# Hybrid attention, node network and scan on one core: phases that are entered through pipelined norms, an earlier load and a split stack

## The chip, the cores and the metric

The kernel runs on one core of one Trainium2 chip. The metric is the device time of one execution in microseconds (us); where several runs were made, their median. The profile shows one execution in more detail.

## What is computed

The input `x` is 4 x 1024 x 128 (float32). Four residual steps follow each other, each on the normalised `x`:

```python
x = x + attn_a(layernorm(x))   # 16 heads of 8, unit length q and k, softmax over 1024 keys, projection
x = x + ffn(layernorm(x))      # 6 nodes, each an 8-head attention over 1024 tokens, then a layer norm
x = x + attn_b(layernorm(x))   # selective scan: 32 states, softplus(delta), a recurrence along 1024 tokens
x = x + ffn(layernorm(x))      # the same six nodes again
```

In the nodes, q, k and v are products of earlier nodes with folded weights, and each node is `act_w * mha + q`.

## The kernel before

`build` calls one phase after another, and an all-engine barrier (in `Phase.release`) stands between two of them: `fold_weights`, `project_first`, `attention("first")`, `between("enter_ffn1")`, `attention("ffn1")`, `between("enter_scan")`, `selective_scan`, `between("enter_ffn2")`, `attention("ffn2")`, `between("leave")`.

**Attention.** The phase first has 8 units (a batch with half of the heads), the two ffn phases 24 units each (a node with a batch). A unit is 32 steps. In a step TensorE computes the exact scores of four 128x512 tiles (`pe_score`, L617), ScalarE takes their exponent (`act_exp`, L721), and TensorE multiplies the probabilities with v two steps later (`pe_pv`, L627). Beside them run 128 rounds per unit, four a step: a round is a rough score (`pe_round`, L600) of which VectorE takes the row maximum (`dve_round`, L847). Rounds run LEAD = 13 steps ahead, so those of the next unit begin in step 19. After 32 rounds POOL splits the maximum into three bf16 parts, TensorE turns it (`pe_turn_max`, L578), ScalarE copies it to `max_rows`, and SP moves that into the stack of q (`sp_max`, L979). The turns stand at steps 4, 12, 20 and 28, and each is wanted by the first score of a group of 8 steps (steps 8, 16, 24 and the next unit's 0).

q and k are held as three bf16 parts each, stacked in 4 + 2 blocks of rows of `q_stack` and `k_stack` (each in two buffers). The four main blocks are all that a round reads; the scores read the other two as well. For each of q and k this takes 12 DMAs of 128 KB (`sp_stack`, L971), issued by SP. Rounds of a new unit waited for all 24 DMAs. SP's program in a unit of phase first was, in order: load of the next unit, context of group 3, maximum 1, reciprocal, stack k, stack q, maximum 2, context of group 0 (`sp_ctx`: one DMA of the denominators `den` and four of `oT`), and so on. VectorE waits for `den` of group 0 behind the rounds of step 16 (`dve_recip`, L858), and its program goes on behind that wait.

**Start of an attention phase.** VectorE (and POOL for the other buffer) fills constants first, and SP's loads wait for the first of them (`sp_load(sp, 0, 0, (s.const, 1))`). VectorE splits k, then q; SP stacks both; TensorE then runs the 52 rounds that lie ahead of step 0, and only then turns the first maximum.

**Between.** 8 groups of 512 tokens, in a loop with registers, one buffer each. A group adds the normalised node (where the phase follows the nodes), takes the norm of `x`, turns it by TensorE, copies it (L1280). For the scan it also projects it; ScalarE takes Abs, Exp and Ln of delta in each group (L1286, L1288, L1290) and VectorE adds to softplus (L1244); POOL splits b and c.

## Time and profile before

| | |
|---|---|
| median of 3 runs | 6307.44 us (6303.20 to 6307.76) |
| the profiled execution | 6312.05 us |
| its span | 6310.1 us |
| TensorE, VectorE, ScalarE, POOL busy | 90%, 83%, 69%, 23% of the span |
| granted TensorE clock, mean | 0.953 of full speed |
| phase first with its start | about 161 to 971 us |
| ffn1, ffn2 | about 1005 to 3300 and 3958 to 6253 us |

The span runs from the first to the last instruction of the profiled execution. The shares of busy time are averages over phases with different limits, so what an edit is worth has to be read where it stands.

### The profile page before, as it was taken

Reading aid. Unit: us, or ns where it says so; the run is one execution under the profiler, and the core shown is the slowest. Engines: PE = TensorE matmul, PEld = TensorE weight load, DVE = VectorE, ACT = ScalarE, POOL = GpSimd, SP = SyncE. Lnnn points to the kernel's source line nnn. Section 1 sums busy time; section 2 is a strip of 40 time slices with the busy share of each in tenths; the row PEclk is TensorE's granted clock in tenths of the full one; section 3 lists DMA queues with packets and bytes.
Section 4 is the critical chain, followed back from the end, with each engine's and each line's share of the span. In section 5 each row is a group of like instructions: output and inputs, shape, how many; then the busy total and the mean of one; then the engine's idle time right before and its main releaser. Section 6 shows DMA issues by size and latency. Waiting matters only on the chain. (4 is left out here: it accounts for less than half of the span.)

```text
span 6310.1 us, 106443 instructions
## 1 busy us (share of the span) xinstructions
PE 5690.0 (90%) x40132; PEld 1743.5 (28%) x40132; DVE 5244.1 (83%) x8871; ACT 4382.2 (69%) x5129; POOL 1422.3 (23%) x1634
## 2 busy tenths in 40 slices
PE   4699994999999999999984787699999999999996
PEld 4122221222222222222221222122222222222221
DVE  4789875988888888888856999688888888888885
ACT  2377771777777777777764565377777777777774
POOL 0122111122122112212202875121222122122210
PEclk8799995999999999999996999799999999999997
DMA  3443322443344344344410000433443443344341
GB/s 126 66 74 64 55 45 59 87 88 63 84 91 71 73 91 90 62 82 91 72 39 21 0 1 7 88 64 80 90 75 71 90 91 64 81 90 80 68 78 48
DMA packets 260641, 435.35 MB, mean 69 GB/s; under 512 B 80304, under 2 KB 101936, under 8 KB 259120
## 3 DMA queue, kind: packets, MB, share of 16 engines
q1 hardware_dynamic: 260144, 428.70, 34.5%
q8 instruction: 314, 5.14, 0.4%
q14 instruction: 183, 1.50, 0.1%
HBM read 168.96 MB, written 47.86 MB: 34 GB/s over the span
## 5 line engine op out<-in xcount | busy, mean ns | idle before, releaser
L847 DVE TENSOR_REDUCE ffn_half_max<-banks 128x1 f32<-128x512 f32 x6144 | 3799.6, 681 | 583.1 <-PE banks L600 556.2
L721 ACT ACTIVATE ffn_probs<-banks 128x1024 f32<-128x1024 f32 x3072 | 2977.4, 1021 | 700.7 <-PE banks L617 679.1
L617 PE MATMUL banks<-ffn_q_stack,ffn_k_stack 64*128 64x512 bf16 (+1 forms) x12288 | 2435.0, 379 | 42.3 <-DMA ffn_q_stack<-ffn_max_rows 11.1
L600 PE MATMUL banks<-ffn_k_stack,ffn_q_stack 64*128 64x512 bf16 x6144 | 2155.9, 386 | 63.6 <-DMA ffn_q_stack<-ffn_q_parts 57.3
L627 PE MATMUL banks<-ffn_probs,ffn_v 128*32 128x512 f32 x12288 | 1635.6, 605 | 0.0
L617 PEld LDWEIGHTS banks<-ffn_q_stack,ffn_k_stack 64*128 64x128 bf16 (+1 forms) x12288 | 728.7, 94 | 1544.4 <-ACT ffn_probs L721 1048.7
L600 PEld LDWEIGHTS banks<-ffn_k_stack,ffn_q_stack 64*128 64x128 bf16 x6144 | 572.0, 94 | 933.5 <-DVE ffn_half_max L847 687.1
L847 DVE TENSOR_REDUCE first_half_max<-banks 128x1 f32<-128x512 f32 x1024 | 634.5, 682 | 93.7 <-PE banks L600 91.0
L824 POOL CAST ffn_max_parts<-ffn_negmax 128x16 bf16<-128x16 f32 x192 | 38.0, 198 | 2795.0 <-DVE ffn_negmax L852 2751.9
L721 ACT ACTIVATE first_probs<-banks 128x1024 f32<-128x1024 f32 x512 | 497.8, 1021 | 159.3 <-PE banks L617 157.0
L617 PE MATMUL banks<-first_q_stack,first_k_stack 64*128 64x512 bf16 (+1 forms) x2048 | 410.3, 387 | 34.9 <-DMA first_q_stack<-first_max_rows 24.9
L600 PE MATMUL banks<-first_k_stack,first_q_stack 64*128 64x512 bf16 x1024 | 372.2, 401 | 57.3 <-DMA first_q_stack<-first_q_parts 55.8
L627 PEld LDWEIGHTS banks<-ffn_probs,ffn_v 128*32 128x32 f32 x12288 | 242.0, 108 | 368.5 <-issue 366.7
L1531 POOL TENSOR_TENSOR scan_hc<-scan_hs,scan_c_sb 128x1024 f32<-128x1024 f32 x128 | 301.2, 2354 | 126.8 <-DVE scan_hs L1498 126.7
L1498 DVE TENSOR_TENSOR_SCAN scan_hs<-banks,scan_bu 128x1024 f32<-128x1024 f32 x128 | 293.2, 2290 | 24.2 <-POOL scan_hc L1531 20.6
L912 POOL TENSOR_TENSOR ffn_oT<-ffn_oT,ffn_rspread 128x512 f32<-128x512 f32 x96 | 122.4, 1275 | 810.6 <-DMA ffn_rspread<-reciprocals 572.1
L627 PE MATMUL banks<-first_probs,first_v 128*32 128x512 f32 x2048 | 276.5, 613 | 0.0
L1397 PE MATMUL banks<-scan_hc,ident 128*128 128x512 f32 x512 | 264.6, 601 | 5.1 <-POOL scan_hc L1531 3.2
L1444 ACT ACTIVATE banks<-scan_in_delta,scan_nega 128x1024 f32<-128x1024 f32 x128 | 143.1, 1118 | 112.0 <-DVE scan_hs L1498 107.9
L617 PEld LDWEIGHTS banks<-first_q_stack,first_k_stack 64*128 64x128 bf16 (+1 forms) x2048 | 123.9, 95 | 291.9 <-ACT first_probs L721 199.6
L1453 ACT ACTIVATE scan_c_sb<-banks 128x512 f32<-128x512 f32 x256 | 138.9, 595 | 83.4 <-PE banks L1377 68.4
L754 ACT ACTIVATE ffn_max_rows<-banks 12x512 bf16<-12x512 f32 x192 | 112.6, 586 | 119.0 <-PE banks L578 119.0
(227 smaller groups left out, 3772.3 us busy)
## 6 DMA issues: line engine op xcount, KB each, us to landing
ffn_k_stack<-ffn_k_parts SPq DMA_DIRECT2D x576, 128.0 KB
ffn_q_stack<-ffn_q_parts SPq DMA_DIRECT2D x576, 128.0 KB, 9.5
ffn_xk<-node_values SPq DMA_DIRECT2D x48, 512.0 KB, 4.5
ffn_xq<-node_values SPq DMA_DIRECT2D x48, 512.0 KB, 5.7
ffn_xv<-node_values SPq DMA_DIRECT2D x48, 512.0 KB, 7.3
ffn_oT<-ffn_ctx_sb SPq DMA_DIRECT2D x768, 32.0 KB, 2.3
ffn_xr<-node_values SPq DMA_DIRECT2D x48, 512.0 KB, 4.2
ffn_rspread<-reciprocals SPq DMA_DIRECT2D x192, 128.0 KB
```

The lines of the kernel that those rows point to most:

```text
L600: nc.tensor.matmul(a_bank(key), qs[pa][rows, 4 * b + pair, qb * P:(qb + 1) * P], ks[pa][rows, 4 * b + pair, half * HALF:(half + 1) * HALF] ...
L617: return nc.tensor.matmul(out[:, b, :], ks[p][rows, at, kb * P:(kb + 1) * P], qs[p][rows, at, (g % 2) * HALF:(g % 2 + 1) * HALF], start=ma ...
L627: mm = nc.tensor.matmul(banks[32 * j:32 * j + 32, PV_BANK, :], vs[p][:, kb, (g // 2) * 4 + j, :], probs[:, (4 * step + j) % RING, :], star ...
L721: nc.scalar.activation(probs[:, at:at + 2, :], b_banks(key), ACT.Exp).then_inc(s.b_taken, 1)
L754: nc.scalar.activation(max_rows[:, :], b_banks(key)[0:12, 0, :], ACT.Copy).then_inc(s.b_taken, 1)
L847: nc.vector.tensor_reduce(half_max[:, g % 2, r % 2, (r % 8) // 2, b, r // 8:r // 8 + 1], a_bank(key), AX.X, ALU.max, negate=True).then_inc ...
L912: nc.gpsimd.tensor_tensor(oT[:, cols], oT[:, cols], rspread[:, cols], ALU.mult).then_inc(s.normed, 1)
L1397: mm = nc.tensor.matmul(banks[:, y_bank + half, :], ident[:, :], hc[g % 4][:, half * HALF:(half + 1) * HALF], start=(n == 0), stop=(n == N ...
L1444: nc.scalar.activation(decay[g % 2], scan["delta"][:, b * S:(b + 1) * S], ACT.Exp, scale=nega[:, n:n + 1]).then_inc(decay_ready, 1)
L1453: nc.scalar.activation(c_sb[g % 2][:, half * HALF:(half + 1) * HALF], banks[:, bc_bank + half, :], ACT.Copy).then_inc(c_out, 1)
L1498: nc.vector.tensor_tensor_scan(hs[g % 2][:, :], decay[g % 2], bu[g % 2][:, :], 0.0, ALU.mult, ALU.add).then_inc(h_ready, 1)
L1531: nc.gpsimd.tensor_tensor(hc[g % 4][:, :], hs[g % 2][:, :], c_sb[g % 2][:, :], ALU.mult).then_inc(hc_ready, 1)
```

## The change

It has four parts. **Between** is written out without a loop: two buffers for each tile, all loads of the nodes at the start, the stages of neighbouring groups interleaved; the norm of `x` is applied by ScalarE (Identity with scale and bias), the layer norm's gain and bias of the nodes are applied in 8 scalar_tensor_tensor of 128x128 on VectorE and one addition on POOL in place of 4 + 3 operations on VectorE; in enter_scan, Exp and Ln are taken once at the end over all tokens. **Start**: loads wait for nothing; the rows of ones are moved by DMA from a small tile in place of four memsets; first two parts of k and of q are split first, SP issues the 8 main DMAs of k, ScalarE's queue the 8 of q, SP the remaining 4 + 4; rounds wait for the main ones alone (`k_main`, `q_main`), the first score for the rest. **Two rounds of rounds**: the first maximum is turned after 44 of the 52 rounds. **Phase first**: in each unit the stack of q is issued behind maximum 2.

```diff
+FIRST_MAX = 44
...
+        self.q_main, self.k_main = s("q_main"), s("k_main")
...
             if a == 0 and b == 1:
-                pe.wait_ge(s.q_stacked, cnt(ua, 192, 192))
-                pe.wait_ge(s.k_stacked, cnt(ua, 192, 192))
+                pe.wait_ge(s.q_main, cnt(ua, 128, 128))
+                pe.wait_ge(s.k_main, cnt(ua, 128, 128))
...
+                    if step == 0 and i == 0:
+                        pe.wait_ge(s.q_stacked, cnt(u, 64, 64))
+                        pe.wait_ge(s.k_stacked, cnt(u, 64, 64))
...
-            for key in ra.ahead:
+            for key in ra.ahead[:FIRST_MAX]:
                 wait(pe, s.a_taken, ra.count_ahead(key) - 3)
                 pe_round(pe, 0, 0, key)
...
             pe_turn_max(pe, b_banks(("max", 0)), 0, 0).then_inc(s.b_filled, 1)
+            for key in ra.ahead[FIRST_MAX:]:
+                wait(pe, s.a_taken, ra.count_ahead(key) - 3)
+                pe_round(pe, 0, 0, key)
...
+        def stack_row(eng, p, parts, stack, part_of, j, b, stacked):
+            row, at = 64 * b + PART_ROW[j], 4 * (b if j < 4 else 1 - b)
+            eng.dma_start(stack[p][row:row + DH, at:at + 4, :], parts[64 * b:64 * b + 64, part_of[j], :]
+                          ).then_inc(stacked, 16)
...
+            act.wait_ge(s.step, 6)
+            stack_main(act, 0, q_parts, qs, Q_PART, s.q_main)
...
-            split_k(dve, nc.vector, 0, 0, (s.b_taken, rb.count_ahead(("k", 0))) if ffn else (s.loaded, load_count))
-            split_q(dve, nc.vector, 0, 1, (s.b_taken, rb.count_ahead(("qh", 0))) if ffn else (s.loaded, load_count))
+            split_first(dve, kf[:, :], rest[:, :], k_part,
+                        (s.b_taken, rb.count_ahead(("k", 0))) if ffn else (s.loaded, load_count), 0)
+            split_first(dve, qf[:, :], rspread[:, :], q_part,
+                        (s.b_taken, rb.count_ahead(("qh", 0))) if ffn else (s.loaded, load_count), 3)
+            dve.wait_ge(s.step, 6)
+            rest_first(rest[:, :], k_part, s.k_split)
+            rest_first(rspread[:, :], q_part, s.q_split)
...
-                sp_stack(sp, n, 1 - p, k_parts, ks, K_PART, s.k_split, s.k_stacked)
-                sp_stack(sp, n, 1 - p, q_parts, qs, Q_PART, s.q_split, s.q_stacked)
+                sp_stack_k(sp, n, 1 - p)
+            if nxt and ffn:
+                sp_stack_q(sp, n, 1 - p)
             sp_max(sp, u, p, 2, rb.count(u, kind, ("max", 2)))
+            if nxt and not ffn:
+                sp_stack_q(sp, n, 1 - p)
...
-            sp_load(sp, 0, 0, (s.const, 1))
-            sp.wait_ge(s.const, constants)
+            sp_load(sp, 0, 0, None)
+            sp.wait_ge(s.const, 1)
+            for p in range(2):
+                for b in range(2):
+                    row, at = 64 * b + SHIFT_ROW, 4 * (1 - b)
+                    sp.dma_start(ks[p][row:row + 3, at:at + 4, :], ones[:, None, :].to_broadcast([3, 4, S])
+                                 ).then_inc(s.ones_moved, 16)
+            sp.wait_ge(s.step, 3)
+            stack_main(sp, 0, k_parts, ks, K_PART, s.k_main)
...
+                def normalise(j):
+                    act.wait_ge(x_ln.shift_ready, j + 1)
+                    wait(act, xT_done, j - 1)
+                    for t in range(4):
+                        op = nc.scalar.activation(xn[j % 2][:, t, :], xres[:, 4 * j + t, :], ACT.Identity,
+                                                  scale=x_ln.rdev[j % 2][:, t:t + 1], bias=x_ln.shift[j % 2][:, t:t + 1])
+                    op.then_inc(x_normed, 1)
...
-                        nc.scalar.activation(emag[:, :], mag[:, :], ACT.Exp, scale=-1.0).then_inc(emag_ready, 1)
-                        act.wait_ge(emag_ready, j + 1)
-                        nc.scalar.activation(log1p[:, :], emag[:, :], ACT.Ln, bias=ones[:, :]).then_inc(log_ready, 1)
...
+                    for b in range(B):
+                        nc.scalar.activation(mag[:, b, :], mag[:, b, :], ACT.Exp, scale=-1.0).then_inc(emag_ready, 1)
```

SP's program in unit 0 of phase first, from the load of unit 1 to the first reciprocal. Before:

```order
L1020 DMA first_v<-first_v 128x2048
L979 DMA first_q_stack<-first_max_rows 3x2x512 x2
L971 DMA first_k_stack<-first_k_parts 16x4x1024 x12
L971 DMA first_q_stack<-first_q_parts 16x4x1024 x12
L979 DMA first_q_stack<-first_max_rows 3x2x512 x2
L986 DMA first_den<-first_ctx_sb 64x1x32
L988 DMA first_oT<-first_ctx_sb 16x512 x4
L994 DMA reciprocals<-first_rden 64x32
```

Of the change:

```order
L1070 DMA first_v<-first_v 128x2048
L1026 DMA first_q_stack<-first_max_rows 3x2x512 x2
L813 DMA first_k_stack<-first_k_parts 16x4x1024 x12
L1026 DMA first_q_stack<-first_max_rows 3x2x512 x2
L813 DMA first_q_stack<-first_q_parts 16x4x1024 x12
L1033 DMA first_den<-first_ctx_sb 64x1x32
L1035 DMA first_oT<-first_ctx_sb 16x512 x4
L1041 DMA reciprocals<-first_rden 64x32
```

The 12 DMAs of q stood ahead of maximum 2 and now stand behind it, still ahead of `den` and `oT`. Units 1 to 6 have the same order.

VectorE's program in the same phase, from the split to the second reciprocal. Of the change:

```order
L848 CAST first_q_parts<-first_q_heads 128x1024
L850 TENSOR_TENSOR first_rspread<-first_q_heads,first_q_parts 128x1024
L852 CAST first_q_parts<-first_rspread 128x1024
L855 TENSOR_TENSOR first_k_parts<-first_rest,first_k_parts 128x1024
L855 TENSOR_TENSOR first_q_parts<-first_rspread,first_q_parts 128x1024
L937 CAST first_ident<-ident 128x128
...
L892 TENSOR_REDUCE first_half_max<-banks 128x1 x24
L903 RECIPROCAL first_rden<-first_den 64x32
L892 TENSOR_REDUCE first_half_max<-banks 128x1 x8
```

The third parts now come behind both first pairs. The reciprocal of group 0 stands where it stood: behind the rounds of step 16 and ahead of those of step 17.

TensorE's program at the start of phase first, from its rounds to the first scores of step 0. Before:

```order
L600 MATMUL banks<-first_k_stack,first_q_stack 128x512 x52
L578 MATMUL banks<-first_ident,first_max_parts 12x128 x4
L617 MATMUL banks<-first_q_stack,first_k_stack 128x512
L600 MATMUL banks<-first_k_stack,first_q_stack 128x512
L617 MATMUL banks<-first_q_stack,first_k_stack 128x512 x2
```

Of the change:

```order
L603 MATMUL banks<-first_k_stack,first_q_stack 128x512 x44
L581 MATMUL banks<-first_ident,first_max_parts 12x128 x4
L603 MATMUL banks<-first_k_stack,first_q_stack 128x512 x8
L620 MATMUL banks<-first_q_stack,first_k_stack 128x512
L603 MATMUL banks<-first_k_stack,first_q_stack 128x512
```

Eight rounds now stand between the turn of the first maximum and the first score.

## Rows read from the trace of the kernel before

**Rows 1.** The page of the kernel before: its span.

```profile
span 6310.1 us, 106443 instructions
```

**Rows 2.** Timeline, start of phase first. Columns: start us, us, engine, line, op.

```profile
161.13 0.35 SPq L1070 DMA_DIRECT2D first_wp<-wp_dram  x1
168.31 0.35 SPq L1018 DMA_DIRECT2D first_k_heads<-first_qk  x1
177.07 0.69 DVE L824 CAST first_k_parts<-first_k_heads 128x1024 bf16<-128x1024 f32 x1
181.16 7.73 SPq L971 DMA_DIRECT2D first_k_stack<-first_k_parts  x12
208.51 1.03 PE L600 MATMUL banks<-first_k_stack,first_q_stack 64*128 64x512 bf16 x3 [55.81 <-DMA first_q_stack<-first_q_parts]
```

**Rows 3.** DMA issues (last: us to landing) and windows (clock, DMA share, GB/s), same start.

```profile
first_v<-first_v SPq DMA_DIRECT2D x1, 1024.0 KB, 5.6
204.00:206.00 2.00, 0.00 (x0) 0.00 (x0) 0.00 (x0) 0.00 (x0) 0.00 (x0) 0.50 1.06 121
```

**Rows 4.** Timeline, start of phase ffn1.

```profile
1004.71 3.54 DVE L878 CAST ffn_ident<-ident 128x128 bf16<-128x128 f32 x1 [4.87 <-PEq L95]
1008.34 0.33 SPq L1011 DMA_DIRECT2D ffn_w<-folded_weights  x1
```

**Rows 5.** Timeline, first maximum of ffn1 and first score after it.

```profile
1084.48 1.63 SPq L979 DMA_DIRECT2D ffn_q_stack<-ffn_max_rows  x2
1087.42 0.58 PE L617 MATMUL banks<-ffn_q_stack,ffn_k_stack 64*128 64x512 bf16 x1 [3.59 <-DMA ffn_q_stack<-ffn_max_rows]
```

**Rows 6.** Timeline, unit 1 of first, steps 12 to 16.

```profile
365.13 0.59 ACT L754 ACTIVATE first_max_rows<-banks 12x512 bf16<-12x512 f32 x1
366.65 1.53 SPq L979 DMA_DIRECT2D first_q_stack<-first_max_rows  x2
375.51 0.58 PE L617 MATMUL banks<-first_q_stack,first_k_stack 64*128 64x512 bf16 x1 [2.73 <-DMA first_q_stack<-first_max_rows]
```

**Rows 7.** One tile (first_k_stack), unit 1: issues (ns, first and last start), landing.

```profile
L971 SPq DMA_DIRECT2D first_k_stack<-first_k_parts x12: 590/600/1716, 349.3 to 357.6; - x12
DMA to landing us min/median/max: 3.4/5.3/7.4
```

**Rows 8.** Windows, unit 1 just after the stall: busy us, granted clock, DMA.

```profile
376.00:378.00 2.00, 2.00 (x12) 0.59 (x8) 1.71 (x3) 0.99 (x1) 0.00 (x0) 0.50 0.00 0
```

**Rows 9.** Timeline, the turns of the maxima in units 0 and 6 of first.

```profile
277.37 0.39 PE L578 MATMUL banks<-first_ident,first_max_parts 128*12 128x128 bf16 x4
299.68 0.39 PE L578 MATMUL banks<-first_ident,first_max_parts 128*12 128x128 bf16 x4
320.25 0.39 PE L578 MATMUL banks<-first_ident,first_max_parts 128*12 128x128 bf16 x4
817.80 0.39 PE L578 MATMUL banks<-first_ident,first_max_parts 128*12 128x128 bf16 x4
843.26 0.39 PE L578 MATMUL banks<-first_ident,first_max_parts 128*12 128x128 bf16 x4
```

**Rows 10.** Timeline, first DMA of enter_scan and first DMA of the scan.

```profile
3303.22 0.35 SPq L1132 DMA_DIRECT2D enter_scan_gb<-ln_gb_dram  x1
3434.72 0.35 SPq L1366 DMA_DIRECT2D scan_cols<-scan_cols_dram  x1
```

**Rows 11.** Timeline, the last group of leave on VectorE.

```profile
6301.05 0.88 DVE L181 BATCH_NORM_STATS2 leave_node_ln_stats<-banks 128x6 f32<-128x128 f32 x4
6303.11 1.37 DVE L202 TENSOR_SCALAR leave_y<-banks,leave_node_ln_mean_var,leave_node_ln_rdev 128x128 f32<-128x128 f32 x4
6306.10 0.69 DVE L1239 TENSOR_TENSOR xres<-xres,leave_yb 128x512 f32 x1 [0.17 <-DVE leave_yb L1236]
```

**Rows 12.** Groups by line: table loads of enter_scan, turned copies of enter_ffn.

```profile
L1288 ACT ACT_TABLE_LOAD x8 | 10.3, 1283 | 0.1
L1280 ACT ACTIVATE enter_ffn_xT<-banks 128x512 f32<-128x512 f32 x16 | 9.6, 597 | 43.1 <-PE banks L1194 43.1
```

More of the change, by code:

```diff
@@ L1149, in group @@
-                def group(j, first=False, last=False):
-                    cols = bass.ds((j % 2) * HALF, HALF)
-                    if add_node and not last:
-                        load(j + 1)
+                    for j in range(NG):
+                        sp.dma_start(nt[:, j, :], nodes[NODES * B + j // 2][:, (j % 2) * HALF:(j % 2 + 1) * HALF]
+                                     ).then_inc(loaded[j], 16)
+                        if j == 0:
+                            sp.dma_start(gb[:, :, :], ln_gb).then_inc(const, 16)
+                            if scan:
+                                sp.dma_start(w_in[:, :], scan["w_in"]).then_inc(w_loaded, 16)
@@ L1158, in group @@
-                        sp.dma_start(out_dram.rearrange("(t p) d -> p t d", p=P)[:, bass.ds(4 * j, 4), :],
-                                     xres[:, bass.ds(4 * j, 4), :]).then_inc(stored, 16)
-                    if scan and not first:
-                        stack(j - 1)
-                if add_node:
-                    load(0)
-                group(0, first=True)
-                with loop(nc, sp, 1, NG - 1) as j:
-                    group(j)
-                group(NG - 1, last=True)
@@ L1188, in group, with turn_node @@
-                def group(j, last=False):
-                    if add_node and not last:
-                        turn_node(j + 1)
+                def turn_node(j):
+                    pe.wait_ge(loaded[j], 16)
+                    wait(pe, scaled_ready, j - 1)
+                    for t in range(4):
+                        mm = nc.tensor.transpose(banks[:, node_bank[j % 2], t * P:(t + 1) * P],
+                                                 nt[:, j, t * P:(t + 1) * P], ident[:, :])
+                    mm.then_inc(turned, 1)
@@ L1261, in _, with node_tiles @@
-                if add_node:
-                    add(0)
-                group(0, first=True)
-                with loop(nc, dve, 1, NG - 1) as j:
-                    group(j)
-                group(NG - 1, last=True)
+                    nc.vector.memset(ones[:, :], 1.0).then_inc(ones_ready, 1)
+                    nc.vector.memset(scan["u"][:, :, 0:D_CONV - 1], 0.0).then_inc(ones_ready, 1)
+                def node_tiles(j):
+                    return lambda t: banks[:, node_bank[j % 2], t * P:(t + 1) * P]
@@ new lines, in _ @@
+                if x_ln:
+                    x_variance(0)
+                for j in range(NG):
+                    more = j + 1 < NG
+                    if add_node and more:
+                        node_variance(j + 1)
+                    if x_ln:
+                        if not add_node and more:
+                            x_variance(j + 1)
+                        x_scale(j)
+                        if add_node and more:
+                            add(j + 1)
+                            x_variance(j + 1)
+                    else:
+                        add(j)
@@ L1300, in _ @@
                 if add_node:
                     node_ln.root(nc, act, 0)
-                group(0)
-                with loop(nc, act, 1, NG - 1) as j:
-                    group(j)
-                group(NG - 1, last=True)
-            if scan:
+                if x_ln:
+                    x_ln.root(nc, act, 0)
+                for j in range(NG):
+                    more = j + 1 < NG
+                    if add_node and more:
+                        node_ln.root(nc, act, j + 1)
+                    if x_ln:
+                        if not add_node and more:
+                            x_ln.root(nc, act, j + 1)
+                        normalise(j)
+                        if scan and j > 0:
+                            take(j - 1)
+                        if add_node and more:
+                            x_ln.root(nc, act, j + 1)
+                        copy_turned(j)
@@ L1328, in selective_scan @@
+                    add_beta(0)
+                    add_beta(1)
+                    for j in range(NG):
+                        if j + 2 < NG:
+                            add_beta(j + 2)
+                        if scan:
+                            split(j)
 def selective_scan(nc, banks, xres, ident, scan, cols_dram, w_out_dram, pick_dram):
```

394 lines of the change are left out of this document (226 added, 168 removed).

## The prediction

> **What bounds the kernel now.** I began with the span, 6310.1 us [rows 1]; the execution took 6312.05 us, 1.95 more, and stands 4.6 us above the median of 6307.44. TensorE is busy for 90% of it, so only places where TensorE waits can give time back. I went through the timeline at each start, at each phase between and along the units of phase first, looking for TensorE rows with idle time ahead of them. The steady units of ffn1 and ffn2 show no wait on the stacks, and the change leaves their order alone; I count nothing there. What remains is four sorts of places.
>
> *Starts.* In phase first TensorE's first round stands at 208.51 behind a wait for the last stack of q, 31.4 us after VectorE began to split k at 177.07 [rows 2]. SP issues twelve stack DMAs in 7.73 us [rows 2], so 24 take some 15.4 us to issue; but they take 27.3 us from 181.16 to the first round. In that stretch the DMA engines are full (share 1.06) at 121 GB/s [rows 3]: a stack DMA of 128 KB is 1.08 us of data. The data are the limit, not the issue.
>
> *The first maximum.* In ffn1 the two DMAs of `max_rows` start at 1084.48 and the first score at 1087.42, after 3.59 us of idle time put down to them [rows 5]. So an undisturbed maximum row takes 2.94 us, with ScalarE's copy of 0.59 [rows 6] ahead of it.
>
> *Units of phase first.* SP issues the maximum of group 2 at 366.65 and the first score that needs it runs at 375.51 [rows 6], 8.9 us later in place of 2.94: it is queued behind the 24 stack DMAs, the first twelve issued from 349.3 to 357.6 with landings up to 7.4 us [rows 7]. TensorE loses 2.73 us there [rows 6], and after it the granted clock is 0.50 [rows 8]. The turns of the maxima give the whole loss: eight undisturbed steps take 20.57 us (299.68 to 320.25), the disturbed eight 22.31 us in unit 0 (277.37 to 299.68) and 25.46 in unit 6 [rows 9], between 24 and 27 in those between; over seven units 33.4 us above seven times 20.57.
>
> *Between.* enter_scan lasts 131.5 us [rows 10], the last group of leave 5.7 us on VectorE [rows 11].
>
> **Early loads.** In first the loads come at 168.31, 7.2 us after `wp` at 161.13 [rows 2]. The change issues them at once: v, the last, about 163.3, and it lands 5.6 us later [rows 3], at 168.9 in place of where the split now starts, 177.07: 8.2 us. In ffn1 the load stands at 1008.34 behind a cast that began at 1004.71 [rows 4]: 3.6 us, and as much in ffn2. Sum 15.4 us.
>
> **Split stack.** Let t be the start of the split of k. SP can issue k's main DMAs from t + 4.5, ScalarE's queue q's from t + 7.3. With 1.05 us of data for each DMA there are two readings. If the two queues share the DMA engines equally, the SP queue has 2.7 DMAs done at t + 7.3, then both go on in pairs; k's main ones end first, and SP's eight remaining DMAs take half of the rate while q's last ones run: 18 to 19 of 24 DMAs are past when q's main ones are. That is t + 25.0 with 1.7 us of landing. If all DMAs are served as they were issued, it is t + 26.2. I take 25.6 against 31.4: 5.8 us a phase, **17.4 us** for three. The bounds are 1.2 us a phase (all 24 pass first, only without the pause between the splits) and 9.2 us (only the 16 main ones run ahead).
>
> The trace shows the full share [rows 3], which speaks against a gain from issuing by a second engine. The Trainium skill, "DMA: Bandwidth & Descriptors", in "Issuing engines are not separate DMA queues", states the same of any kernel: several issuing engines save only the issue time. The same page, "Queues, rings and completion order", has each DMA engine serve its queues in turn; that is the first reading and would give 6.4 us a phase, against 5.2 by the second. So what the split gives comes from eight fewer DMAs that are waited for, not from ScalarE's queue.
>
> **First maximum after 44 rounds.** Eight rounds of about 0.6 us (4.8 us) now cover the copy and the DMA, 3.5 us. The 3.59 us of idle time [rows 5] go, in each of three phases: **10.8 us**; bounds 0 and 3.6 each. What hides the chain is those eight rounds; without them it is 3.6 us again.
>
> **Between.** *enter_scan:* three table loads a group go (1283 ns each [rows 12], 3.85 us), and so does the row from norm to softplus of one group after the other. With two buffers a group costs what its busiest engine does. VectorE: two norms with four statistics of 0.88 us in all [rows 11], eight operations on 128x128 at 1.37/4 = 0.34 us, one of 128x512 at 0.69 [rows 11], and about 1.3 us of small ones: 6.5 us. TensorE comes to about 7 at the half clock that it has in such phases; I take 6.8. Eight groups are 54.4 us, the first group's way in is about 5, and Exp, Ln and the softplus over all tokens behind the last group about 25: 84.5 us for 131.5, say **46 us**, range 40 to 52. *leave:* the group of 5.7 us falls to 4.4 (0.88, eight of 0.34, 0.7 of small ones): **9.5 us** over the groups. *enter_ffn1 and enter_ffn2:* their turned copies wait 43.1 us in 16 groups for TensorE, 2.7 us each [rows 12], with 0.6 us of own work: the chain of one group, not an engine. Overlapped groups would be near 2.9 us in place of 3.4, and a longer way in takes some back: 2 us each, **4 us**, range 0 to 12 in both.
>
> **The stack of q behind maximum 2 in phase first.** This removes the 33.4 us above: maximum 2 then stands behind twelve DMAs alone, which are through by then (357.6 + 7.4 = 365.0 [rows 7], and it is issued at 366.65). But what is late next is `den` of group 0. Call S the start of step 16, 7.0 us after the issue of maximum 2. SP issues q's twelve from S - 5.4; at the rate of k's in that place (349.3 to 365.0 for twelve, 1.3 us each [rows 7]) they have landed at S + 10.1. `den` is issued behind them, about S + 3, and lands at about S + 10.4, as the maximum rows of before did 8.9 us after their issue behind full queues [rows 6]. VectorE's reciprocal stands behind the four rounds of step 16, S + 2.8, and all its rounds behind it wait: 7.6 us. TensorE fills the free banks and stops at the last round of step 17, which would stand at S + 4.3 and now stands at S + 11.4: 7.1 us. The clock then falls to half, as it did after a stall of 2.73 us [rows 8]; the losses of before were about 2 us larger than their stalls. That is 9.1 us in each of seven units, 64 us against the 33.4 that go: **30 us lost**. q's main DMAs land at S + 5.3, before step 19 at S + 7.7 wants them; no stall is counted there. The stall in a unit may be 0 (`den` through early, as with only a few small packets in each queue) or 10.
>
> **The sum.** 15.4 + 17.4 + 10.8 + 46 + 9.5 + 4 = 103.1 us given, 30 lost: 73.1. The span falls to 6237.0, the execution to 6239.0, and a median that stands 4.6 us below it is **6234.3 us**.
>
> **Rivals.**
> A. *The wait for `den` is hidden.* For it: `den` is tiny, four rounds stand ahead of the reciprocal, and queues that serve a small DMA between big ones would land it early. Against it: the maximum rows, as small, took 8.9 us behind the same DMAs [rows 6]. Then only the 33.4 us show, less what q's late stack costs: 6171 us; halfway, 6200.
> B. *The starts don't give what I count.* If rounds must in effect see all 24 DMAs pass (their common rate [rows 3] decides), the three phases give 1.2 us each in place of 5.8: 13.8 us less, 6248.
> C. *Slower.* The new stall at step 17 leaves TensorE at half its clock [rows 8] and the unit never recovers before the next stall; eight steps that take 20.57 us [rows 9] at full clock would take several us more each time. It decides from the point where a unit loses 103/7 = 14.7 us net; with 15 us more in each than counted, the sum is +105 us: 6339. Against it: before, the eight steps behind a stall of the same sort were back at 20.57 us.
>
> **Chances.** My forecast 0.65 (own range 6215 to 6255, from the bounds of enter_scan, the starts and 2 us a unit), A with its halfway case 0.23, B 0.09, C 0.03. The range 6172 to 6258 takes in A's and B's times and leaves out less than 2 in 10. Within 0.2% (12.6 us, about what a measurement of this kernel can tell from no change) I see only an accident of C: 0.02. Faster 0.95, slower 0.03.
>
> **What would show it.** Right: in the profile after, the first round of first about 14 us earlier and 25.6 us behind the split; no idle time of TensorE at the first score; the scan's first DMA some 85 us behind enter_scan's; in units 0 to 6 of first a wait of VectorE's reciprocal for `den` of some 7 us and a stall of TensorE's rounds in step 17, with none at step 16. Wrong: no such wait (A), a start still 30 us behind the split (B), or a granted clock of 0.5 over more than the few us behind each stall (C). A stall of another kind in the ffn units, where I count nothing, would break the sum altogether.

## The result, and the profile after

The changed kernel takes 6252.46 us (median of 3 runs, 6245.77 to 6255.34) against 6307.44 us: a ratio of 0.9907, 95% interval [0.9894, 0.9921], 55 us faster. The forecast was 6234.3 us, so the gain is 18 us smaller than forecast. Of these, 4.6 us are only the step from the profiled execution to the median: the changed kernel's profiled execution is itself the median run, where that of before stood 4.6 us above its own. The span, which does not have this step in it, fell by 59.4 us, for a forecast of 73.1, from 6310.1 [rows 1] to the 6250.7 of this page:

```profile
span 6250.7 us, 105739 instructions
```

**Starts.** Timeline at the start of phase first, changed kernel:

```profile
162.82 0.42 SPq L1070 DMA_DIRECT2D first_v<-first_v  x1
168.61 0.69 DVE L848 CAST first_k_parts<-first_k_heads 128x1024 bf16<-128x1024 f32 x1 [2.35 <-DMA first_v<-first_v]
196.03 1.03 PE L603 MATMUL banks<-first_k_stack,first_q_stack 64*128 64x512 bf16 x3 [43.80 <-DMA first_q_stack<-first_q_parts]
226.79 0.63 PE L620 MATMUL banks<-first_q_stack,first_k_stack 64*128 64x512 bf16 x1
```

They answer to [rows 2, 5]: the split starts 8.5 us earlier, the first round stands 27.4 us behind it (31.4 before), and the first score has no idle time ahead of it and follows 30.8 us after the first round. In the ffn phases the round follows the split after 26.6 and 26.3 us, and the score follows the round after 30.8 us in both.

**A unit of first.** Timeline around step 16 of unit 0:

```profile
263.25 7.67 SPq L813 DMA_DIRECT2D first_q_stack<-first_q_parts  x12
270.96 0.64 SPq L1033 DMA_DIRECT2D first_den<-first_ctx_sb  x1
271.65 3.29 SPq L1035 DMA_DIRECT2D first_oT<-first_ctx_sb  x4
277.99 0.34 DVE L903 RECIPROCAL first_rden<-first_den 64x32 f32<-64x32 f32 x1 [6.42 <-DMA first_den<-first_ctx_sb]
278.94 0.60 PE L603 MATMUL banks<-first_k_stack,first_q_stack 64*128 64x512 bf16 x1 [6.53 <-DVE first_half_max L892]
```

This is the forecast chain in three rows: `den` is issued behind q's stack, VectorE's reciprocal waits 6.42 us for it, and TensorE's round waits 6.53 us for VectorE. The stall stands in each of the seven units, at 6.1 to 6.9 us. Behind it the granted clock is 0.50, as in the window just after:

```profile
279.00:281.00 2.00, 2.00 (x10) 0.24 (x10) 1.67 (x3) 1.02 (x1) 0.00 (x0) 0.50 0.04 8
```

The turns of maxima 2 and 3 of unit 1, 26.20 us apart before (the first two rows) and 28.8 here (20.57 undisturbed [rows 9]):

```profile
364.71 0.39 PE L578 MATMUL banks<-first_ident,first_max_parts 128*12 128x128 bf16 x4
390.91 0.39 PE L578 MATMUL banks<-first_ident,first_max_parts 128*12 128x128 bf16 x4
355.28 0.39 PE L581 MATMUL banks<-first_ident,first_max_parts 128*12 128x128 bf16 x4
384.08 0.39 PE L581 MATMUL banks<-first_ident,first_max_parts 128*12 128x128 bf16 x4
```

**Between.** The first DMA of enter_scan and the first of the scan, in the changed kernel (85.4 us apart for the 131.5 of [rows 10]), and a group of enter_ffn1 on ScalarE and TensorE:

```profile
3307.56 0.33 SPq L1241 DMA_DIRECT2D enter_scan_nt<-node_values  x1
3392.96 0.34 SPq L1500 DMA_DIRECT2D scan_cols<-scan_cols_dram  x1
```

```profile
993.80 1.64 ACT L1379 ACTIVATE enter_ffn_xn<-xres,enter_ffn_x_ln_shift,enter_ffn_x_ln_rdev 128x128 f32<-128x128 f32 x4
995.49 1.11 PE L1289 MATMUL banks<-ident,enter_ffn_xn 128*128 128x128 f32 x4 [2.31 <-ACT enter_ffn_xn L1379]
996.64 0.60 ACT L1387 ACTIVATE enter_ffn_xT<-banks 128x512 f32<-128x512 f32 x1 [1.20 <-PE banks L1289]
997.23 1.64 ACT L1379 ACTIVATE enter_ffn_xn<-xres,enter_ffn_x_ln_shift,enter_ffn_x_ln_rdev 128x128 f32<-128x128 f32 x4
```

One group follows the other after 3.43 us (993.80 to 997.23), no faster than the 3.41 of before. The buffers are double, but ScalarE normalises a group (1.64), waits for TensorE's turn of the same group (1.20) and copies it (0.60), in a row.

The whole span by parts, from the two traces (us; a minus is time given back; a part begins with the first operation of its phase, table loads aside):

| part | forecast | measured |
|---|---|---|
| up to the split, three phases | -15.4 | -13.3 |
| split to first round, three phases | -17.4 | -14.0 |
| first round to first score, three phases | -10.8 | -12.7 |
| units of first | +30 | +27.6 |
| enter_scan | -46 | -46.2 |
| leave | -9.5 | -9.3 |
| enter_ffn1 and enter_ffn2 | -4 | +3.6 |
| bodies of ffn1, ffn2 and scan, not touched | 0 | +4.9 |
| sum | -73.1 | -59.4 |

### The profile page after: what moved, and what is told of

It reads as the page before. It is cut to its first block and busy times, and to the rows that moved or that the text cites. A ratio compares the mean times of both kernels' runs of the same rounds, so it can differ in the third digit from the quotient of the medians.

```text
span 6250.7 us, 105739 instructions
## 1 busy us (share of the span) xinstructions
PE 5692.6 (91%) x40132; PEld 1741.0 (28%) x40132; DVE 5175.0 (83%) x8804; ACT 4395.9 (70%) x5204; POOL 1421.2 (23%) x1644
```

## Experiments

All but e10 start from the changed kernel. The kernel before ran beside each of them; ratios are to it, and its median was 6310 to 6313 us there. The same part of a kernel varies by 2 to 3 us from one trace to the next (the scan with enter_ffn2 behind it takes 525.1 or 527.5 us in kernels that share this code, a load at a start varies by 2 us), so differences of a few microseconds are read from the part that was edited and not from the total. No edit changes what is computed.

| kernel | median us | ratio, 95% interval |
|---|---|---|
| e1 q's stack ahead of maximum 2 again | 6217.09 | 0.9854 [0.9837, 0.9870] |
| e2 den ahead of q's stack | 6236.98 | 0.9886 [0.9869, 0.9902] |
| e3 reciprocals later | 6237.55 | 0.9889 [0.9873, 0.9906] |
| e4 one queue, main first | 6235.95 | 0.9886 [0.9869, 0.9902] |
| e5 den and oT ahead of q's stack | 6200.78 | 0.9824 [0.9811, 0.9838] |
| e6 rest behind the context | 6188.83 | 0.9802 [0.9789, 0.9816] |
| e7 copy one group late | 6226.69 | 0.9864 [0.9849, 0.9879] |
| e8 maximum after 52 | 6257.12 | 0.9912 [0.9897, 0.9927] |
| e9 changed kernel again | 6249.76 | 0.9899 [0.9884, 0.9914] |
| e10 before, early loads alone | 6305.34 | 0.9988 [0.9979, 0.9997] |
| e11 fills back | 6255.73 | 0.9910 [0.9894, 0.9925] |
| e12 e6, e4 and e7 together | 6153.41 | 0.9747 [0.9734, 0.9761] |

### e1: the moved stack moved back

```diff
             if nxt:
                 sp_stack_k(sp, n, 1 - p)
-            if nxt and ffn:
+            if nxt:
                 sp_stack_q(sp, n, 1 - p)
             sp_max(sp, u, p, 2, rb.count(u, kind, ("max", 2)))
-            if nxt and not ffn:
-                sp_stack_q(sp, n, 1 - p)
```

> The changed kernel with one part undone: in phase first the stack of q is issued ahead of maximum 2 again. In the changed kernel the turns of maxima 2 and 3 of a unit stand 28.6 to 30.0 us apart, in the kernel before 22.3 to 27.1; over seven units 61 us against 33 above seven times 20.57. Theory (the 12 DMAs of q delay den, and VectorE's reciprocal waits for it, 6.42 us in unit 0): the wait for den goes, the stall at step 16 comes back at 1.7 to 4.3 us, and the kernel is 28 us faster than the changed one, 6224 us. Rival (the stall in step 17 is put down to den but comes from the rounds' own stack DMAs): the intervals stay near 29 us and the time near 6252, or it gets slower, to 6285, with both stalls.

The den stall is gone and the old one is back: from turn 2 to turn 3 the units take 22.1 to 27.0 us, and the score of step 16 waits again, as in unit 1:

```profile
349.48 1.54 SPq L1026 DMA_DIRECT2D first_q_stack<-first_max_rows  x2
359.35 0.37 PE L620 MATMUL banks<-first_q_stack,first_k_stack 64*128 64x512 bf16 x1 [3.53 <-DMA first_q_stack<-first_max_rows]
```

From the first score of first to the start of enter_ffn1 it is 728.3 us, 756.9 in the changed kernel: 28.6 us, the expected size. The medians differ by 35 us, or 33 from e9; the rest is in parts that the edit does not touch. This edit of the change is a loss by itself.

### e2 and e3: only `den` earlier, and only the reciprocal later

```diff
             if nxt and not ffn:
+                sp_den(sp, u, 0)
                 sp_stack_q(sp, n, 1 - p)
...
-            sp_ctx(sp, u, 0)
+            if nxt and not ffn:
+                sp_oT(sp, u, 0)
+            else:
+                sp_ctx(sp, u, 0)
```

> The changed kernel with the one DMA of the denominators of group 0 issued ahead of the 12 of the stack of q in phase first (oT stays behind them). Theory (den is late only because of what stands ahead of it in SP's program): den lands about 2 us after its issue, VectorE does not wait in step 16, and the eight steps of each unit come back to 20.6 us: seven times 8.75 us, 61 us less than the changed kernel, 6191 us. Rival (the DMA engines are what is full, so that q's main DMAs, now 0.7 us later, stop the rounds of step 19 instead): a stall of 1 to 5 us moves to step 19, 6200 to 6225 us.

```diff
-                elif step in (16, 22, 29):
-                    dve_recip(dve, u, (step - 16) // 6)
+                elif step in ((16, 22, 29) if ffn else (20, 24, 29)):
+                    dve_recip(dve, u, (16, 22, 29).index(step) if ffn else (20, 24, 29).index(step))
```

> The changed kernel with SP's order kept and VectorE's program changed in phase first: the reciprocals of groups 0 and 1 stand behind the rounds of steps 20 and 24 in place of 16 and 22. den still lands late. Theory (the price is what is queued behind the waiting instruction on VectorE, not the late data): den lands some 10 us after the start of step 16 and step 20 starts at 10.3, so that at most 1 to 2 us of wait are left in a unit; 6191 to 6205 us. Rival (late data as such costs, by the chain from den over the reciprocal to SP's next DMAs, maximum 3 among them): SP waits for the reciprocal ahead of maximum 3, and TensorE stalls at step 24 instead: 6230 to 6260 us.

Both theories missed, and by about the same amount: 6237 us where 6191 (e2) and 6191 to 6205 (e3) were expected. The time of e3 lies in its rival's range, but for the most part not for the rival's reason: the eight steps behind turn 3, with step 24 in them, are only 0.3 to 1.2 us too long. In e2 the reciprocal waits no more, and another instruction does. Timeline of unit 0 in e2:

```profile
264.65 9.01 SPq L813 DMA_DIRECT2D first_q_stack<-first_q_parts  x12
272.18 0.33 DVE L903 RECIPROCAL first_rden<-first_den 64x32 f32<-64x32 f32 x1
273.70 2.50 SPq L1041 DMA_DIRECT2D first_oT<-first_ctx_sb  x4
280.54 0.60 ACT L738 ACTIVATE first_ctx_sb<-banks 128x512 f32<-128x512 f32 x1 [5.86 <-issue]
281.28 1.08 PE L630 MATMUL banks<-first_probs,first_v 128*32 128x512 f32 x4 [5.27 <-ACT first_ctx_sb L738]
```

ScalarE copies the context of group 1 into the one `ctx_sb`, so it must wait until the `oT` DMAs of group 0 have read it; they stand behind q's stack too. "issue" is how the row names a wait that the profile puts down to nothing; the last of the four DMAs of `oT` lands at 280.2 us, just ahead of the copy. In e3 the row names them:

```profile
279.98 0.60 ACT L738 ACTIVATE first_ctx_sb<-banks 128x512 f32<-128x512 f32 x1 [5.34 <-DMA first_oT<-first_ctx_sb]
```

TensorE waits 4.4 to 5.3 us for this copy in all seven units of e2 and 4.1 to 4.8 us in those of e3; the turns stand 27.5 to 28.5 and 26.4 to 27.6 us apart. Two late transfers lay on top of each other, and taking one away uncovered the other.

### e5: both ahead

```diff
             sp_max(sp, u, p, 2, rb.count(u, kind, ("max", 2)))
-            if nxt and not ffn:
-                sp_stack_q(sp, n, 1 - p)
             if kind != "first":
                 sp.wait_ge(s.b_taken, rb.count(u, kind, ("mix_prev", 0)))
             sp_ctx(sp, u, 0)
+            if nxt and not ffn:
+                sp_stack_q(sp, n, 1 - p)
```

> The changed kernel with the whole context of group 0 (den and the four oT) issued ahead of the 12 stack DMAs of q in phase first. With den alone ahead the wait of VectorE was gone, but ScalarE's copy of the context of group 1 waited 5.86 us for oT of group 0 to land, and TensorE behind it 4.4 to 5.3 us in each unit (turns 27.5 to 28.5 us apart). Theory (two waits lay on top of each other behind q's stack, den on VectorE and oT on ScalarE, and either stops TensorE): both go, the eight steps come to 20.6 to 22 us, q's main DMAs land 3 us later than in the changed kernel and cost at most 1.5 us a unit at step 19: 6190 to 6202 us. Rival (the queue is full whatever the order, and a third instruction waits next): a stall of 3 to 5 us in each unit at step 19 or later, 6215 to 6237 us.

Expected and measured agree. The intervals are 21.5 to 24.3 us. What is left, 1 to 3.7 us a unit, is q's main DMAs coming late for the rounds of step 19. In each of the seven units the first round of the next unit waits 0.7 to 2.0 us and starts 0.1 us after the eighth DMA of q's stack has landed. In unit 3 of e5 that one lands at 540.75:

```profile
540.84 0.37 PE L603 MATMUL banks<-first_k_stack,first_q_stack 64*128 64x512 bf16 x1 [1.99 <-issue]
```

### e6: the rest behind the context

```diff
-            if nxt:
+            if nxt and ffn:
                 sp_stack_k(sp, n, 1 - p)
-            if nxt and ffn:
                 sp_stack_q(sp, n, 1 - p)
+            elif nxt:
+                sp.wait_ge(s.k_split, cnt(n, 1, 1))
+                stack_main(sp, 1 - p, k_parts, ks, K_PART, s.k_main)
+                sp.wait_ge(s.q_split, cnt(n, 1, 1))
+                stack_main(sp, 1 - p, q_parts, qs, Q_PART, s.q_main)
             sp_max(sp, u, p, 2, rb.count(u, kind, ("max", 2)))
-            if nxt and not ffn:
-                sp_stack_q(sp, n, 1 - p)
...
             sp_ctx(sp, u, 0)
+            if nxt and not ffn:
+                stack_rest(sp, 1 - p, k_parts, ks, K_PART, s.k_stacked)
+                stack_rest(sp, 1 - p, q_parts, qs, Q_PART, s.q_stacked)
```

> The changed kernel with another order in phase first: k main and q main (16 DMAs), maximum 2, den and oT of group 0, then k rest and q rest (8). The first score of the next unit alone needs the rest, some 30 us later. Theory (each stack DMA takes 1.1 to 1.3 us of a full queue; what counts is how many stand ahead of maximum 2, of den and oT, and of the next unit's rounds): the 16 are through by 20 us behind the first, about when maximum 2 is issued, its rows land 3 us later and ahead of step 16, and nothing waits: all 61 us of the units' excess go, 6191 us, with intervals of 20.6 to 21 us. Rival (16 DMAs ahead are still too many for maximum 2): a stall of 1 to 2 us at step 16 as with all 24 ahead, 6205 to 6212 us.

The turns of maxima 1, 2 and 3 of unit 0 in e6:

```profile
241.04 0.39 PE L581 MATMUL banks<-first_ident,first_max_parts 128*12 128x128 bf16 x4
261.81 0.39 PE L581 MATMUL banks<-first_ident,first_max_parts 128*12 128x128 bf16 x4
282.37 0.39 PE L581 MATMUL banks<-first_ident,first_max_parts 128*12 128x128 bf16 x4
```

All seven intervals from turn 2 to turn 3 are 20.6 us, the undisturbed length: 61 us less than in the changed kernel, as expected, and the medians differ by 61 to 64. The split into main and rest, which the change made for the starts alone, also takes away what e5 leaves in the units.

### e4: one queue, the main DMAs first

```diff
-            act.wait_ge(s.step, 6)
-            stack_main(act, 0, q_parts, qs, Q_PART, s.q_main)
...
             stack_main(sp, 0, k_parts, ks, K_PART, s.k_main)
+            sp.wait_ge(s.step, 6)
+            stack_main(sp, 0, q_parts, qs, Q_PART, s.q_main)
             sp.wait_ge(s.k_split, 1)
```

> The changed kernel with all stack DMAs at a phase's start issued by SP, in the order k main (8), q main (8), k rest (4), q rest (4); ScalarE issues none. In the changed kernel the first round stands 27.4, 26.6 and 26.3 us behind the start of k's split, in the kernel before 31.4. Theory (data are the limit at 1.05 us for each DMA, and what counts is how many stand ahead of the last main one): 16 in place of some 20 to 24, so the first round comes 22 to 23.5 us behind the split and the kernel is 9 to 14 us faster than the changed one, 6239 to 6243 us. Rival (two issuing engines are what brings the gain, by issue time): SP needs 0.63 us for each, the last of 16 is issued 10 us behind the first, and the first round is no earlier or later than with two, 26 to 29 us; 6252 to 6260 us.

Start of phase first in e4:

```profile
169.84 0.69 DVE L846 CAST first_k_parts<-first_k_heads 128x1024 bf16<-128x1024 f32 x1 [3.76 <-DMA first_v<-first_v]
177.76 5.09 SPq L813 DMA_DIRECT2D first_q_stack<-first_q_parts  x8
191.63 1.03 PE L603 MATMUL banks<-first_k_stack,first_q_stack 64*128 64x512 bf16 x3 [39.58 <-DMA first_q_stack<-first_q_parts]
```

The first round stands 21.8 us behind the split in all three phases, where the changed kernel has 27.4, 26.6 and 26.3: 14.8 us won. That is a little more than expected (22 to 23.5 us). SP starts q's DMAs 7.9 us behind the split, ScalarE in the changed kernel 5.3 us:

```profile
173.91 5.97 ACTq L813 DMA_DIRECT2D first_q_stack<-first_q_parts  x8
```

The later start costs nothing. The edit does two things at once, since with one engine the rest also stands behind all main DMAs. The landings in phase first tell them apart. In the changed kernel 20 of the 24 DMAs have landed when the first round starts, four of k's rest among them, since SP goes on to issue those while ScalarE issues q's; from the first landing to the twentieth each takes 1.12 us. In e4 it is 16 DMAs at 1.04 us each, and 1.04 is also the figure of the kernel before, where SP issues all. By these figures about 4.2 of the 5.6 us in this phase are the order (four DMAs fewer) and 1.5 us the rate. A run that keeps two engines and only holds the rest back was not made. The rule of the Trainium skill, "DMA: Bandwidth & Descriptors", in "Issuing engines are not separate DMA queues", agrees with these numbers: the second engine saved only issue time, and the issue was not the limit.

### e7: the copy one group late

```diff
-                        copy_turned(j)
+                        if add_node:
+                            copy_turned(j)
+                        elif j > 0:
+                            copy_turned(j - 1)
+                if x_ln and not add_node:
+                    copy_turned(NG - 1)
```

> The changed kernel with one line moved in between: where there is no node to add (enter_ffn1, enter_ffn2), ScalarE copies the turned group j - 1 behind normalise(j), in place of the turned group j. In the changed kernel a group takes 3.43 us, as before (3.41): ScalarE normalises for 1.65 us, waits 1.2 us for TensorE's four turns of the same group and copies 0.6 us, so that the buffers are not used. Theory (the chain inside ScalarE's program sets the group): a group becomes 2.5 us (1.65 + 0.2 + 0.6), each phase 6 to 7 us shorter, 6239 us. Rival (the group is bound by the store or by the root's chain over VectorE): 3.4 us a group stay, 6252 us.

ScalarE and TensorE in enter_ffn1 of e7:

```profile
992.07 1.64 ACT L1379 ACTIVATE enter_ffn_xn<-xres,enter_ffn_x_ln_shift,enter_ffn_x_ln_rdev 128x128 f32<-128x128 f32 x4
993.61 0.58 ACT L1387 ACTIVATE enter_ffn_xT<-banks 128x512 f32<-128x512 f32 x1
994.18 1.64 ACT L1379 ACTIVATE enter_ffn_xn<-xres,enter_ffn_x_ln_shift,enter_ffn_x_ln_rdev 128x128 f32<-128x128 f32 x4
```

ScalarE's copy has no idle time ahead of it, and a group takes 2.11 us. From the first operation to the last copy each phase takes 20.9 us in place of 30.5, 19 us in both; the medians differ by 23 to 26 us. I had expected 2.5 us a group, with 0.2 us between the operations; in the rows neighbouring ones overlap by some 0.1 us instead.

### e8: the first maximum after 52

```diff
-FIRST_MAX = 44
+FIRST_MAX = 52
```

> The changed kernel with the first maximum turned after all 52 rounds of a phase's start, as in the kernel before. From the first round to the first score the changed kernel takes 30.8 us in first and in ffn1, the kernel before 35.0. Theory (8 rounds of 0.6 us hide the copy and the DMA of the maximum): idle time of 3.5 us comes back at the first score of the three phases, with a little lost to the clock behind it: 11 to 13 us slower, 6263 to 6265 us. Rival (the gain of 4.2 us is another's, as with the constants that TensorE no longer waits for): no more than 3 us slower, 6255 us.

```profile
231.26 0.58 PE L620 MATMUL banks<-first_q_stack,first_k_stack 64*128 64x512 bf16 x1 [3.51 <-DMA first_q_stack<-first_max_rows]
```

The idle time is back, and from the first round to the first score it is 34.9, 35.0 and 35.0 us for 30.8: 12.6 us in the edited parts, as expected. The total shows only 5 to 7 us above the changed kernel's (11 to 13 were expected), with intervals that overlap, so the total alone would settle nothing.

### e10 and e11: loads or fills

e10 is the kernel before with one edit, that the loads of a start wait for nothing (the two hunks inside `sp_load` that this needs are left out here):

```diff
-            sp_load(sp, 0, 0, (s.const, 1))
+            sp_load(sp, 0, 0, 0 if not ffn else None)
```

> The kernel before with one part of the change alone: the loads at the start of the three attention phases wait for nothing. The fills stay as they were. Theory 1, the step of the prediction (the loads set the split): 8.2 us in first and 3.6 in each ffn phase, 15.4 us faster than the kernel before, ratio 0.9976. Theory 2 (VectorE's fills set it: in first they end at 177.04 and the split stands at 177.07, and v had landed at 175.70; in ffn1 they end at 1018.20 and the split stands at 1021.04): nothing in first, 2.8 us in each ffn phase, 5.6 us faster, ratio 0.9991.

In e10 the load of v is issued at 162.94 in place of 170.1, and the split has not moved beyond the 0.4 us by which the whole phase starts earlier:

```profile
162.94 0.42 SPq L1022 DMA_DIRECT2D first_v<-first_v  x1
173.12 3.47 DVE L881 MEMSET first_k_stack<- 3x4096 bf16 x1 [0.91 <-issue]
176.62 0.69 DVE L824 CAST first_k_parts<-first_k_heads 128x1024 bf16<-128x1024 f32 x1
```

In the ffn phases the split comes 2.9 us earlier in each, 5.8 us with both; the median is 6.7 us below that of the kernel before. e11 is the changed kernel with the fills of before:

```diff
-            nc.vector.memset(ones[:, :], 1.0).then_inc(s.const, 1)
+            def fill():
+                nc.vector.tensor_copy(ident16[:, :], ident[:, :]).then_inc(s.const, 1)
+                for b in range(2):
+                    row = 64 * b + SHIFT_ROW
+                    nc.vector.memset(ks[0][row:row + 3, 4 * (1 - b):4 * (1 - b) + 4, :], 1.0).then_inc(s.const, 1)
...
-            for p in range(2):
-                for b in range(2):
-                    row, at = 64 * b + SHIFT_ROW, 4 * (1 - b)
-                    sp.dma_start(ks[p][row:row + 3, at:at + 4, :], ones[:, None, :].to_broadcast([3, 4, S])
```

> The changed kernel with the rows of ones of the stack of k written by memsets again (two on VectorE ahead of the split, two on POOL) in place of the four DMAs, and the cast of ident ahead of the split; the loads stay early. Theory 2 (VectorE's fills set the split in first): the split stands at about 177 again in place of 168.6, 8 us slower in first and about the same in the ffn phases, where the fills end 1 us ahead of the split: 8 us slower than the changed kernel. Theory 1 (early loads are enough): the same time as the changed kernel, with the split at 169 in first.

```profile
173.87 3.47 DVE L922 MEMSET first_k_stack<- 3x4096 bf16 x1 [0.91 <-issue]
177.37 0.69 DVE L847 CAST first_k_parts<-first_k_heads 128x1024 bf16<-128x1024 f32 x1
```

The split stands at 177.4 again, with v loaded early. Both sides agree: in first the loads were hidden behind VectorE's fills. The fills gone with the loads left late was not run; in the kernel before v landed 5.6 us after its issue at 170.1, 1.4 us ahead of the split, so that would have given some 1.4 us. It takes both edits for the 8.5 us. The total of e11 shows only 3 to 6 us of the 8, within what the untouched parts vary by.

### e9 and e12: the changed kernel again, and the three edits together

> The changed kernel itself, beside the three others of this call, since the runs before this one are compared with a median from another chip. All theories: 6252 us within 6 us, ratio 0.9907 to the kernel before within 0.001; the gain in parts as in its first profile (units of first 28.5 to 30 us from turn 2 to turn 3, rounds 26.3 to 27.4 us behind the split, 30.8 us to the first score).

> The changed kernel with three edits that gave time one by one: the order of e6 in the units of first (16 main DMAs, maximum 2, context of group 0, the 8 of the rest), all stack DMAs of a start on SP with the main ones first (e4), and ScalarE's copy one group late in enter_ffn (e7). The three touch different places (units of first; starts; between). If they add up: 61 + 15 + 19 us, 95 us less than the changed kernel, 6157 us, ratio 0.976 to the kernel before. Rival (the starts and the units share SP's queue, so that one gives back what the other gains): 6165 to 6180 us.

e9 repeats the changed kernel: 28.2 to 29.7 us from turn 2 to turn 3, 27.4, 26.6 and 26.5 us to the first round, 30.8 to the first score. e12 takes 6153.41 us (6157 expected), ratio 0.9747, and its parts are those of its three sources: 20.6 us in all seven units, 21.8 us from split to round, 20.9 and 21.6 us for the two enter_ffn phases. The three gains add up, and this version beats both kernels.

## Why the prediction was right, and where it was not

The largest step, the lost time of the moved stack, held by its mechanism. That the sum came out as near as it did is in part luck: several terms were wrong in ways that cancelled, as told below.

**The moved stack.** The step held: `den` late, VectorE's reciprocal waiting 6.42 us (forecast 7.6), TensorE stalled in step 17 for 6.1 to 6.9 us (forecast 7.1), some 2 us more at half the clock, +27.6 us net (forecast +30). e1 undoes it and the part gives 28.6 us back. What the prediction did not see is that `oT`, issued in the same place, holds ScalarE's copy by nearly as long. It made no difference to the forecast, since the larger wait covers the smaller; it made the first remedies, e2 and e3, give 12 to 15 us where 47 to 61 were expected.

**enter_ffn.** The step that failed: "Overlapped groups would be near 2.9 us in place of 3.4". I costed the engines and not ScalarE's program order. The chain inside one group stayed, at 3.43 us, and with a longer way in the two phases lost 3.6 us for a forecast gain of 4. e7 shows the cause by moving one line.

**Early loads.** The sum was nearly right (13.3 for 15.4), the cause as told was not: "8.2 us" was put down to the loads in first, but the early loads alone move nothing there; the fills have to go too (e10, e11). That the change took them away as well, for another reason, is luck of the prediction. In the ffn phases 1.3 and 3.6 us came of 3.6 each. In ffn1 the load of xv landed 9.1 us after its issue, in ffn2 6.8; in e9, the same program, it was 6.9 and 8.7. The spread shows only where the four DMAs of ones are issued right behind this load (5.7 to 9.1 us). Without them, in the kernel before, e10 and e11, all six such loads take 6.6 to 7.1 us. So these DMAs may be its cause; no run tests them by themselves.

**Split stack.** Mis-sized: 14.0 us for 17.4. The first round came 26.3 to 27.4 us behind the split, for a value taken at 25.6. The difference is larger than it looks, since two errors cancel in part. In phase first SP starts 2.7 us behind the split (taken: 4.5) and ScalarE 5.3 (taken: 7.3), so the DMAs themselves took 3.6 us longer than counted: 20 land ahead of the round and not 18 to 19, at 1.12 us each and not 1.05. The trace does not decide between the two readings, shares or order of issue: the two engines issue in turn there, and both put four of the rest ahead of q's last. That what counts is how many DMAs stand ahead of the last main one, and not the issue time, was argued in the prediction and is shown by e4; that two issuing engines also lower the rate was not seen. Rival B (1.2 us a phase) did not come: it is 4.0, 4.8 and 5.2.

**First maximum, enter_scan, leave.** The first maximum gave 12.7 us for 10.8 (35.0 to 30.8 us in each phase, e8). enter_scan gave 46.2 for 46, and leave 9.3 for 9.5, and both are nearer than their working deserves. Where VectorE begins the first group of enter_scan and ends its part of the last:

```profile
3311.26 0.89 DVE L1175 BATCH_NORM_STATS2 enter_scan_node_ln_stats<-banks 128x6 f32<-128x128 f32 x4 [3.52 <-PE banks L1275]
3369.97 0.16 DVE L1196 SCALAR_TENSOR_TENSOR enter_scan_x_ln_shift<-enter_scan_x_ln_mean_var,enter_scan_x_ln_rdev 128x4 f32<-128x4 f32 x1
```

The way in took 3.7 us (taken: 5), the eight groups 58.9 (54.4), and what lies behind them 22.8 (25). (131.5 less the 84.5 of the working is 47; 46 was taken.) The clock was not at half either: over most of the groups of before (3322 to 3416 us) it was granted at 0.74. In leave a steady group took 4.0 us for a forecast 4.4, but the first one lost 4 us beside the addition that the change gave to POOL and that the prediction took as free; the last section shows it.

**The rest of the difference** is 4.9 us in bodies that the change does not touch. Rival A (the wait for `den` is hidden) did not come, since that wait is there in every unit (its 6171 us also lies just below the range that was said to take it in); nor did rival C (half the clock until the next stall): the eight steps from turn 3 to the next unit's first take 20.6 us again.

What stays open: whether the DMAs of ones delay the loads of the ffn starts, and what of e4's gain two engines would give with the rest held back.

## What to carry to other kernels

Before an issue is moved behind a bulk of transfers, list everything that the same program issues after it, with the engine that waits for each: here two small transfers of one group held two engines, and removing one wait only uncovered the other. Order by deadline and not by tensor: the parts that are needed first from all stacks, then the small urgent ones, then the rest (e6). At the starts this order from one issuing engine beat two engines of which one went on to the rest (e4). Two buffers overlap nothing as long as one engine's program has the producer and the consumer of the same group next to each other.

## What the runs showed of the hardware

A cast of 128x128 on VectorE takes 0.15 us in the changed kernel's ffn start, the first row below. It took 3.54 us in [rows 4], where it ended 0.1 us behind a memset of POOL. e11, which has POOL's memsets back, shows it in phase first, in the other two rows; the cast ends 0.1 us behind the second memset:

```profile
1018.36 0.15 DVE L921 CAST ffn_ident<-ident 128x128 bf16<-128x128 f32 x1
161.44 7.06 POOL L999 MEMSET first_k_stack<- 3x4096 bf16 x2 [160.99 <-POOLq L96]
165.99 2.59 DVE L919 CAST first_ident<-ident 128x128 bf16<-128x128 f32 x1
```

The same shows on a tiny operation, in enter_scan of the changed kernel (0.17 us in the last groups of leave, where POOL is idle):

```profile
3339.10 1.15 POOL L1449 TENSOR_TENSOR enter_scan_bc_parts<-enter_scan_bc_rest,enter_scan_bc_parts 64x512 bf16<-64x512 f32 x1
3339.62 1.88 DVE L1182 TENSOR_SCALAR ter_scan_node_ln_var_eps<-er_scan_node_ln_mean_var 128x4 f32<-128x4 f32 x1
3340.22 1.26 POOL L1434 TENSOR_TENSOR xres<-xres,enter_scan_gb 128x512 f32<-128x512 f32 x1
```

It starts while POOL's first operation runs and ends 0.02 us behind the second, which follows without a pause. By the Trainium skill, "SBUF — State Buffer", section "Who interferes with whom", VectorE's cast and tensor_scalar may use the pair of ports that GpSimd works through, and whoever comes second is blocked until the other's instruction ends; the rows agree. So part of the 3.6 us by which the ffn loads of before were late was POOL's memset and not VectorE's own work.

The change pays for this in leave, where it put the additions of `gb` on POOL. VectorE's four additions into `xres` of the first group take 5.09 us, each ending some 0.15 us behind one of POOL's; those of a later group, with POOL idle, take 1.14:

```profile
6210.90 9.95 POOL L1434 TENSOR_TENSOR xres<-xres,leave_gb 128x512 f32<-128x512 f32 x8 [13.83 <-DMA leave_gb<-ln_gb_dram]
6215.91 5.09 DVE L1333 SCALAR_TENSOR_TENSOR xres<-leave_scaled,leave_node_ln_rdev,xres 128x128 f32<-128x128 f32 x4
6235.76 1.14 DVE L1333 SCALAR_TENSOR_TENSOR xres<-leave_scaled,leave_node_ln_rdev,xres 128x128 f32<-128x128 f32 x4
```

No run moves these additions away, so what they cost in all is open.
